# A selective-scan block with a sinusoidal branch on eight cores: two phases of 1024 tokens, warm-up states by sums, and PSUM in pairs of banks

## The chip, the cores and the metric

The kernel runs on all eight cores of one Trainium2 chip. The 16384 tokens are cut into eight runs of 2048, one for each core, and every core runs the same program. The metric is the device time in microseconds (us) of the slowest core. A core has five engines with queues of their own: PE (TensorE, matmuls), ACT (ScalarE, functions of one input), DVE (VectorE), POOL (GpSimd) and SP (SyncE, which here only issues DMAs). Work of different engines is ordered by semaphores alone; work of one engine runs in the order in which it was queued, so that an instruction that waits holds back all that stands behind it.

## What is computed

```python
xn = layernorm(x)                                   # 16384 tokens x 1024
delta = softplus(xn @ Wd.T + bd)
a_pos = softplus(a_log) + 1e-4                      # 1024 x 16 states
state = exp(-delta * a_pos) * state + delta * b_param * xn      # over tokens
y = state.sum(-1)                                   # over the 16 states
attn = y @ Wo.T + bo
real = xn @ cos(theta + theta_noise)
imag = xn @ sin(phi + phi_noise)
out = x + attn + sqrt(real**2 + imag**2)
```

## The kernel before

The recurrence over tokens is a DVE scan (`tensor_tensor_scan`): one instruction runs `state = abar * state + v` along the tokens, for 128 of the 1024 channels (a d tile, `dt`) and one of the 16 states. A core can't know the state with which its 2048 tokens begin, so it also scans the 128 tokens ahead of them as a warm-up: 2176 tokens, 17 tiles of 128, of which the first gives no output.

The tokens go in three phases of 768, 768 and 640 (`PSTART`, `PLEN`). A phase and a d tile make a unit `u` (24 units); a unit has one round of 16 scans, the first and the last unit have two (`ROUNDS`, 26 rounds, 416 scans; a scan's number is `g`, its state `n`). For each scan ACT writes `abar = exp(delta * nega)` (L857) into one of `NAB` = 4 buffers, DVE scans it against the product `v = delta * x` that lies in PSUM (L879) into one of `NGR` = 8 buffers `grot`, and PE sums the 16 states, weighted with `b_param`, by matmuls with a diagonal matrix `bdg` (L786). That sum is queued `LAG` = 5 scans later. The matrix is a mask that POOL writes (L220). ACT copies the sum to `ybf` (L800) and carries the last column of each four scans to the next phase (`gcar`, L890). Before a unit PE projects (L288), ACT makes the softplus (L301, L308) and DVE the product of `delta` and an f32 slice of x (`emit_vm`, L422), which was written to DRAM transposed (L275) and comes back by SP.

The other work is spread over the scans by hand: jobs are registered at a scan's number and go into the queues from there (`on_act`, `on_pe`, `on_dve`, `at`). `job_ln` normalizes the later token tiles: statistics on DVE (L237 to L240), normalization on POOL (L254), transposes on PE (L266), copies on ACT (L460), a cast on POOL (L467). `job_trig` makes cos and sin of the two matrices, two row blocks at a time: sums on POOL (L493), sines on ACT (L503), with a table load before and after. `emit_bo3` splits the bias in three bf16 parts by twelve POOL instructions in a row (L699 to L710). `job_ffn` has four matmul groups for each token tile (L549), squares on ACT (L565), a sum on POOL (L571), a root as Ln and Exp on ACT (L578, L580), a sum on POOL with the input (L584) and a store of this residual to DRAM. `job_out` reads it back, multiplies `ybf` with Wo (L624), copies by ACT (L641), adds on POOL (L649) and stores; for the last two tiles DVE adds instead (`evac_tail`, L663).

PSUM has eight banks of 512 f32 columns. Two products of 768 columns take three banks, the state sum one and a half, and the last three are handed out one after the other (`next_bank`) to all matmul jobs.

Of the kernel before, what the change touches and what calls it, by code (L numbers as in the profile page):

```python
# [10 lines left out]

# [26 lines left out]


ROUNDS = ([(0, 0, 0, 384), (0, 0, 384, 768)]  # L40
          + [(0, dt, 0, 768) for dt in range(1, 8)]
          + [(1, dt, 0, 768) for dt in range(8)]
          + [(2, dt, 0, 640) for dt in range(7)]
          + [(2, 7, 0, 384), (2, 7, 384, 640)])


def _build():
# [19 lines left out]
    with es:  # L67
# [4 lines left out]
        wo_bf = sbuf("wo_bf", [P, 8192], BF16)  # L72
        cos_bf = sbuf("cos_bf", [P, 8192], BF16)
        sin_bf = sbuf("sin_bf", [P, 8192], BF16)
        bdg = sbuf("bdg", [P, 2 * NST * P], BF16)
        xnbf = sbuf("xnbf", [P, NDT * TTOT], BF16)
        ybf = sbuf("ybf", [P, NYB * TP], BF16)
        x32 = sbuf("x32", [P, 2 * TP])
        delta = sbuf("delta", [P, 2 * TP])
        spe = sbuf("spe", [P, TP])  # L80
        abar = sbuf("abar", [P, NAB * TP])
        grot = sbuf("grot", [P, NGR * TP], BF16)
        xs = sbuf("xs", [P, 2 * D])
        xt = sbuf("xt", [P, 2 * D])
        wk = sbuf("wk", [P, 8 * D])
        gcar = sbuf("gcar", [P, P], BF16)
# [4 lines left out]
        tmpa = sbuf("tmpa", [P, P])  # L91
# [4 lines left out]
        rstd = sbuf("rstd", [P, NTILE])  # L96
        ps = es.enter_context(nc.psum_tensor("ps", [P, 4096], F32))
# [5 lines left out]
        Y0 = 1536  # L103
        BANK = (2560, 3072, 3584)
# [48 lines left out]
        bank_i = [0]  # L153
        bank_free = [("S", 0)] * 3
        x_free_t = [0, 0]
        xt_free = [[], []]
# [4 lines left out]
        vm_at = {}  # L161
# [3 lines left out]
        car_s = {}  # L165
        bdg_ok = {}
        unit_scan_v = {}
        unit_diag_t = {}
        yev_s = {}
        ybf_free_t = {}  # L170
        wd_ok = {}
        trig_s = {}
        wo_ok = [0]

        def next_bank():
            i = bank_i[0] % 3
# [808 lines left out]
```

How the kernel before makes its waits and increments, by code:

```python
def _build():  # L47
# [66 lines left out]
        def wait(e, s, v):  # L114
            if v is None or v <= 0:
                return
            if wm.get((e, s), 0) >= v:
                return
            wm[(e, s)] = v
            h = semh[s]
            ops[e].append(lambda eng, h=h, v=v: eng.wait_ge(h, v))
# [5 lines left out]
        def run(e, fn, inc=None, k=1):  # L127
            if inc is None:
                ops[e].append(fn)
                return None
            cnt[inc] += k
            v = cnt[inc]
            h = semh[inc]
            ops[e].append(lambda eng, fn=fn, h=h, k=k: fn(eng).then_inc(h, k))
            return v
# [762 lines left out]
            if pe_q:  # L898
                pe_go(pe_due(10 ** 9))
            while act_q and (act_q[0][0] <= now[0] + 3 or not pe_q):
                act_q.pop(0)[2]()
        for j in (15, 16):
            job_out(j, 0, 0, tail=True)
        while pe_q:
            pe_go(pe_due(10 ** 9))
        for o in range(2):
            f = cnt[f"O{o}"]
            ops["sync"].append(lambda eng, o=o, f=f: eng.wait_ge(semh[f"O{o}"], f))
        blk = es.enter_context(nc.Block())
```

## Time and profile before

| | |
|---|---|
| median of 3 runs | 744.34 us (744.31 to 745.23) |
| profiled execution | 744.95 us, span of the slowest core (core 1) 743.4 us |
| spans of the eight cores | 738.4 to 743.4 us, granted TensorE clock 0.794 to 0.824 |
| DVE, ACT, PE, POOL busy | 92%, 74%, 63%, 39% of the span |

The span goes from the first to the last instruction of a core. Busy time is given in us, the duration of one instruction in ns. An idle time in brackets stands ahead of the instruction that it preceded, with what ended it. Busy shares are means over the whole span; the stretches are read by themselves below.

### The profile page before, as it was taken

Reading aid. Unit: us, or ns where it says so; the run is one execution under the profiler, and the core shown is the slowest. Engines: PE = TensorE matmul, PEld = TensorE weight load, DVE = VectorE, ACT = ScalarE, POOL = GpSimd, SP = SyncE. Lnnn points to the kernel's source line nnn. Section 1 sums busy time; section 2 is a strip of 40 time slices with the busy share of each in tenths; the row PEclk is TensorE's granted clock in tenths of the full one; section 3 lists DMA queues with packets and bytes.
Section 4 is the critical chain, followed back from the end, with each engine's and each line's share of the span. In section 5 each row is a group of like instructions: output and inputs, shape, how many; then the busy total and the mean of one; then the engine's idle time right before and its main releaser. Section 6 shows DMA issues by size and latency. Waiting matters only on the chain.

```text
span 743.4 us, 8685 instructions; the slowest of 8 cores (738.4 to 743.4 us)
## 1 busy us (share of the span) xinstructions
PE 470.6 (63%) x2120; PEld 211.5 (28%) x2120; DVE 683.6 (92%) x512; ACT 547.2 (74%) x838; POOL 292.8 (39%) x138
## 2 busy tenths in 40 slices
PE   2555553544535656976866876767778687764592
PEld 1312220211202322432423333333334333331140
DVE  4559999999999999999999999999999999999931
ACT  3458977868878777777779787886787778877730
POOL 1751553454254872244544345231333333332030
PEclk9996665766656898889999999888889999995596
DMA  8398419854251103234143152310322313232023
GB/s 236 113 206 247 122 70 218 222 169 119 77 158 47 59 4 104 78 132 161 40 135 123 69 164 79 103 46 29 104 85 103 131 60 107 75 104 105 2 111 116
DMA packets 40081, 82.43 MB, mean 111 GB/s; under 512 B 2656, under 2 KB 20192, under 8 KB 40032
## 3 DMA queue, kind: packets, MB, share of 16 engines
q1 hardware_dynamic: 37984, 77.94, 32.4%
q0 software_dynamic: 2048, 3.93, 3.7%
q8 instruction: 19, 0.31, 0.2%
q14 instruction: 30, 0.25, 0.1%
HBM read 60.10 MB, written 25.69 MB: 115 GB/s over the span
## 4 chain that ended last, share of the span: by engine, by line
DVE 34%; PE 22%; ACT 19%; issue 19%; DMA 3%; POOL 2%; DVEq 1%; ACTq 0%; POOLq 0%; SPq 0%
DVE grot L879 30%; ACT abar L857 10%; PE ps L549 6%; PE ps L786 6%; PE ps L288 5%; PE ps L624 5%; ACT spe L301 2%; DVE ps L422 1%; ACT ybf L800 1%; DMA wk<-resd 1%; DVE bn L237 1%; DVE bn L238 1%; DMA xs<-xin 1%; DMA out<-wk 1%; ACT wk L565 1%
## 5 line engine op out<-in xcount | busy, mean ns | idle before, releaser
L879 DVE TENSOR_TENSOR_SCAN grot<-abar,gcar,ps 128x768 bf16<-128x768 f32 (+3 forms) x416 | 629.3, 1588 | 21.6 <-ACT abar L857 18.9
L857 ACT ACTIVATE abar<-delta,nega 128x768 f32<-128x768 f32 (+3 forms) x416 | 347.8, 850 | 119.4 <-DVE grot L879 116.9
L786 PE MATMUL ps<-grot,bdg 128*128 128x256 bf16 (+3 forms) x800 | 193.6, 348 | 230.6 <-DVE grot L879 163.9
L786 PEld LDWEIGHTS ps<-grot,bdg 128*128 128x128 bf16 x800 | 67.2, 102 | 350.5 <-issue 323.4
L288 PE MATMUL ps<-xnbf,wd_bf 128*128 128x384 bf16 (+1 forms) x384 | 85.2, 383 | 5.4 <-DVE xnbf L342 3.0
L254 POOL TENSOR_SCALAR xs<-xs,mv,rstd 128x1024 f32<-128x1024 f32 x11 | 44.3, 4027 | 81.4 <-DVE grot L879 73.0
L549 PE MATMUL ps<-cos_bf,xnbf 128*128 128x512 bf16 x256 | 70.0, 423 | 0.5 <-ACT wk L641 0.5
L584 POOL TENSOR_TENSOR wk<-wk 128x1024 f32<-128x1024 f32 x16 | 38.5, 2404 | 79.8 <-ACT wk L580 79.8
L549 PE MATMUL ps<-sin_bf,xnbf 128*128 128x512 bf16 x256 | 67.6, 412 | 0.0
L571 POOL TENSOR_TENSOR wk<-wk 128x1024 f32<-128x1024 f32 x16 | 38.3, 2394 | 74.2 <-ACT wk L565 74.2
L624 PE MATMUL ps<-wo_bf,ybf 128*128 128x512 bf16 x256 | 65.1, 400 | 0.0
L220 POOL TENSOR_SCALAR_AFFINE_SELECT bdg<-csts 128x2048 bf16<-128x2048 f32 x24 | 48.2, 2006 | 36.7 <-PE ps L786 33.4
L649 POOL TENSOR_TENSOR wk<-wk 128x1024 f32<-128x1024 f32 x14 | 33.0, 2355 | 67.2 <-ACT wk L641 67.2
L288 PEld LDWEIGHTS ps<-xnbf,wd_bf 128*128 128x128 bf16 x384 | 43.6, 115 | 41.6 <-issue 27.8
L493 POOL TENSOR_TENSOR wk<-wk 128x1024 f32<-128x1024 f32 x16 | 37.3, 2351 | 11.4 <-DMA wk<-thn 11.4
L565 ACT ACTIVATE wk<-ps 128x512 f32<-128x512 f32 x64 | 37.2, 582 | 4.6 <-PE ps L549 4.5
L549 PEld LDWEIGHTS ps<-cos_bf,xnbf 128*128 128x128 bf16 x256 | 26.5, 106 | 33.2 <-issue 11.1
L549 PEld LDWEIGHTS ps<-sin_bf,xnbf 128*128 128x128 bf16 x256 | 26.5, 105 | 32.2 <-issue 9.7
L624 PEld LDWEIGHTS ps<-wo_bf,ybf 128*128 128x128 bf16 x256 | 26.3, 103 | 30.2 <-issue 6.0
L301 ACT ACTIVATE spe<-ps,csts 128x384 f32<-128x384 f32 (+1 forms) x48 | 26.5, 552 | 10.8 <-PE ps L288 9.8
L467 POOL CAST xnbf<-xt 128x1024 bf16<-128x1024 f32 x11 | 11.4, 1037 | 51.4 <-ACT xt L460 34.7
L308 ACT ACTIVATE delta<-spe 128x384 f32<-128x384 f32 (+1 forms) x48 | 24.3, 507 | 4.4
(61 smaller groups left out, 314.0 us busy)
## 6 DMA issues: line engine op xcount, KB each, us to landing
wk<-xin SPq DMA_DIRECT2D x20, 512.0 KB, 6.3
resd<-wk SPq DMA_DIRECT2D x16, 512.0 KB, 3.0
wk<-resd SPq DMA_DIRECT2D x16, 512.0 KB, 4.9
out<-wk SPq DMA_DIRECT2D x14, 512.0 KB, 3.0
xs<-xin SPq DMA_DIRECT2D x13, 512.0 KB, 7.6
xnt<-xt SPq DMA_DIRECT2D x13, 512.0 KB, 3.8
x<-xnt SPq DMA_DIRECT2D x15, 384.0 KB, 7.4
wk<-tht SPq DMA_DIRECT2D x8, 512.0 KB, 9.2
```

The source lines that it names most:

```text
L220: bdg_ok[u] = ("G", pool(lambda e: e.affine_select(out=dst, in_=src, pattern=[[0, NST], [-1, P]], base=0, channel_multiplier=1, compare_op ...
L254: fn = (lambda e: e.tensor_scalar(out=src, in0=src, scalar1=mv[:, 2 * i:2 * i + 1], scalar2=rstd[:, i:i + 1], op0=ALU.subtract, op1=ALU.mult))
L288: t = run("tensor", lambda e, k=k: e.matmul(ps[:, BANK[b]:BANK[b] + c1 - c0], wd_bf[:, dt * D + k * P:dt * D + (k + 1) * P], xnbf[:, k * T ...
L301: s1 = act(lambda e: e.activation(out=spe[:, c0:c1], in_=ps[:, BANK[b]:BANK[b] + c1 - c0], func=AF.Exp, bias=bdc_s[:, dt:dt + 1]))
L549: t = run("tensor", lambda e, k=k: e.matmul(ps[:, BANK[b]:BANK[b] + 512], xnbf[:, k * TTOT + j * P:k * TTOT + (j + 1) * P], mat[:, k * D + ...
L565: s_ = act(lambda e: e.activation(out=dst[:, h * 512:(h + 1) * 512], in_=ps[:, BANK[b]:BANK[b] + 512], func=AF.Square))
L571: g = pool(lambda e: e.tensor_tensor(out=r2, in0=r2, in1=i2, op=ALU.add))
L584: g2 = pool(lambda e: e.tensor_tensor(out=r2, in0=r2, in1=wks(sl), op=ALU.add))
L624: t = run("tensor", lambda e, k=k, sl=sl: e.matmul(ps[:, BANK[b]:BANK[b] + 512], ybf[:, sl * TP + c:sl * TP + c + P], wo_bf[:, k * D + h * ...
L786: diag_t[g] = run("tensor", lambda e, x0=x0, x1=x1: e.matmul(ps[:, Y0 + x0:Y0 + x1], bdg[:, (par * NST + n) * P:(par * NST + n + 1) * P], ...
L857: exp_s[g] = act(lambda e, a=a, ln=ln, par=par, c0=c0, c1=c1, dt=dt, n=n: e.activation(out=abar[:, a:a + ln], in_=delta[:, par * TP + c0:p ...
L879: scan_v[g] = dve(lambda e, gs=gs, a=a, ln=ln, par=par, c0=c0, c1=c1, dt=dt, n=n: e.tensor_tensor_scan(out=grot[:, gs:gs + ln], data0=abar ...
```

## The change

The tokens of d tile 0 still run over the warm-up tile, but for the other seven d tiles the state behind the warm-up is now calculated without scans (`job_warm`): as the state begins at zero, it is a sum over the 128 tokens of `delta * x` times `exp(nega * D)`, where D is the sum of the later deltas. DVE forms D by one scan of 127 columns, backwards; POOL multiplies it with `nega` for 16 states at once (2048 columns), ACT takes one exponential of 2048 columns, POOL multiplies with `delta * x` and adds halves, seven times, into `gcar`. The two phases that follow have 1024 tokens each, so that there are 16 units in 20 rounds: 320 scans, most of 1024 columns. PSUM is laid out anew: one product of 1024 columns (two banks), one state sum (two banks) and two pairs of banks for all matmul jobs, each held until ACT has copied it in one instruction. There are three `abar` buffers instead of four, six `grot` buffers instead of eight, and the state sum follows three scans behind. Carries go for two states instead of four. The start handles nine token tiles instead of six and begins scanning with two. The sines go in batches of three and two row blocks, one batch after the other, and the bias split and the FFN jobs are registered when the last sines are queued. ACT's jobs are let go against an account (`act_credit`). For the last tiles the output sum is split: bias and five of eight d tiles are added to the residual ahead (`job_acc`), the other three at the end (`job_fin`).

```diff
-TP = 768
-PTILES = ((0, 6), (6, 12), (12, 17))
-NGR = 8
-NAB = 4
-LAG = 5
+TP = 1024
+PB = (128, 1152)
+PTILES = ((1, 9), (9, 17))
+NGR = 6
+NAB = 3
+LAG = 3
...
+ROUNDS = ([(0, 0, 0, 256), (0, 0, 256, 640), (0, 0, 640, 1152)]
+          + [(0, dt, 128, 1152) for dt in range(1, 8)]
+          + [(1, dt, 1152, 2176) for dt in range(7)]
+          + [(1, 7, 1152, 1664), (1, 7, 1664, 2048), (1, 7, 2048, 2176)])
...
-        Y0 = 1536
-        BANK = (2560, 3072, 3584)
+        Y0 = 1024
+        PAIR = (2048, 3072)
...
+        def take_pair():
+            i = min((i for i in range(2) if pair_free[i] is not None), key=lambda i: pair_last[i])
+            wait_all("tensor", pair_free[i])
+            pair_free[i] = None
...
+            if eng == "scalar":
+                wait("gpsimd", "S", s_r)
+                wait("gpsimd", "V", v_st)
+                g = pool(lambda e: e.tensor_scalar(
+                    out=nmr[:, i:i + 1], in0=mv[:, 2 * i:2 * i + 1], scalar1=rstd[:, i:i + 1],
+                    scalar2=-1.0, op0=ALU.mult, op1=ALU.mult))
+                wait("scalar", "G", g)
+                wait("scalar", "S", s_r)
+                return "S", act(lambda e: e.activation(
+                    out=src, in_=src, func=AF.Identity, bias=nmr[:, i:i + 1],
+                    scale=rstd[:, i:i + 1]))
...
+        def job_warm(u, step):
+            dt = u % 8
+            st = {}
+            wait("sync", xnt_ok[0][0], xnt_ok[0][1])
+            wait_all("sync", wm_last["x"])
+            st["x"] = load("LXW", wmx[:], xnt[dt, :, 0:P])
+
+            def done(b, t):
+                def sp():
+                    st["d"] = emit_softplus(dt, wmd[:], b, P, t, wm_last["d"])
+                    on_dve(now[0] + 2, later)
+                on_act(now[0] + 1, 650, sp)
+
+            def later():
+                wait("vector", "S", st["d"])
+                wait_all("vector", wm_last["s"])
+                v = dve(lambda e: e.tensor_tensor_scan(
+                    out=wms[:, P - 2::-1], data0=one1[:, 0:P - 1], data1=wmd[:, P - 1:0:-1],
+                    initial=0.0, op0=ALU.mult, op1=ALU.add))
...
+                g = pool(lambda e: e.tensor_tensor(
+                    out=E3, in0=na, in1=wms[:].unsqueeze(1).to_broadcast([P, NST, P]),
+                    op=ALU.mult))
+                gx = pool(lambda e: e.tensor_tensor(out=wmx[:], in0=wmx[:], in1=wmd[:],
+                                                    op=ALU.mult))
...
+                on_act(now[0] + 3, 1950, lambda: expo(g, gx))
+
+            def expo(g, gx):
+                wait("scalar", "G", g)
+                s = act(lambda e: e.activation(out=E, in_=E, func=AF.Exp))
+                at(now[0] + 3, lambda: reduce(s, gx))
+
+            def reduce(s, gx):
+                wait("gpsimd", "S", s)
+                wait("gpsimd", "G", gx)
+                g = pool(lambda e: e.tensor_tensor(
+                    out=E3, in0=E3, in1=wmx[:].unsqueeze(1).to_broadcast([P, NST, P]),
+                    op=ALU.mult))
+                wm_last["x"] = [("G", g)]
+                n = P // 2
+                while n >= 1:
+                    wait("gpsimd", "G", g)
+                    dst = E3[:, :, 0:n] if n > 1 else gcar[:, dt * NST:(dt + 1) * NST].unsqueeze(2)
+                    g = pool(lambda e, n=n, dst=dst: e.tensor_tensor(
+                        out=dst, in0=E3[:, :, 0:n], in1=E3[:, :, n:2 * n], op=ALU.add))
+                    n //= 2
+                warm_g[u] = g
...
+        for dt in range(1, 8):
+            s = first[dt] - 26 if dt > 1 else 23
+            at(s, lambda dt=dt, s=s: job_warm(dt, s))
...
+        cuts = (0, 3, 6, 9, 12, 14, 16)
+        at(34, lambda: job_trig([trig_jobs[a:b] for a, b in zip(cuts, cuts[1:])], 1))
+        at(86, load_wo)
+
+        def trig_end():
+            emit_bo3()
+            s0 = now[0] + 2
+            for n, j in enumerate(range(1, 17)):
+                s = s0 + ((243 - s0) * n) // 16
+                at(s, lambda j=j, s=s: job_ffn(j, s))
+
+        for n, i in enumerate(range(9, 17)):
+            s = 42 + 11 * n
+            at(s, lambda i=i, s=s: job_ln(i, s + 5, "gpsimd"))
+        for n, j in enumerate(range(1, 9)):
+            s = 166 + 9 * n
+            at(s, lambda j=j, s=s: job_out(j, s))
+        for n, j in enumerate(range(9, 17)):
+            at(254 + n, lambda j=j: job_acc_load(j))
+            if j < 16:
+                at(256 + 3 * n, lambda j=j, s=256 + 3 * n: job_acc(j, s))
...
+            while act_q and act_q[0][0] <= g and (act_credit > 0 or g >= NG):
+                fn = act_q.pop(0)
+                act_credit -= fn[3]
+                fn[2]()
...
+        b = take_pair()
+        t15 = [emit_wo(15, b, h, range(NEAR, 8), False, True) for h in range(2)]
+        for h in range(2):
+            emit_fin_dve(15, b, h, t15[h])
+        pair_free[b] = [("V", cnt["V"])]
+        b = take_pair()
+        for h in range(2):
+            t = emit_wo(16, b, h, range(8), True, True)
+            emit_fin_dve(16, b, h, t)
```

## Rows read from the trace of the kernel before

**Rows 1.** Page, busy us, share, instructions; then a group's count, busy, mean ns.
```profile
PE 470.6 (63%) x2120; PEld 211.5 (28%) x2120; DVE 683.6 (92%) x512; ACT 547.2 (74%) x838; POOL 292.8 (39%) x138
...
L879 DVE TENSOR_TENSOR_SCAN grot<-abar,gcar,ps 128x768 bf16<-128x768 f32 (+3 forms) x416 | 629.3, 1588 | 21.6 <-ACT abar L857 18.9
```
**Rows 2.** Stretches: length, busy PE, PEld, DVE, ACT, POOL, clock, DMA, GB/s.
```profile
77.00:690.00 613.00, 402.43 (x1846) 178.67 (x1843) 608.35 (x406) 484.76 (x713) 255.27 (x114) 0.82 0.33 103
...
300.00:400.00 100.00, 75.25 (x364) 35.17 (x363) 99.63 (x68) 79.48 (x124) 44.39 (x19) 0.94 0.31 102
```
**Rows 3.** Waits of DVE from 77 to 690: us in total, times, longest.
```profile
DVE grot L879 <- ACT abar L857: 2.4, 3, 1.7
```
**Rows 4.** Groups by form on DVE: count, busy us, mean ns, idle before.
```profile
L879 DVE TENSOR_TENSOR_SCAN grot<-abar,gcar,ps 128x768 bf16<-128x768 f32 x240 | 412.3, 1792 | 2.8 <-ACT abar L857 1.7 <-ACT gcar L890 1.1
...
L879 DVE TENSOR_TENSOR_SCAN grot<-abar,gcar,ps 128x384 bf16<-128x384 f32 x48 | 44.4, 997 | 14.6 <-ACT abar L857 13.1 <-ACT gcar L890 1.4
...
L879 DVE TENSOR_TENSOR_SCAN grot<-abar,gcar,ps 128x256 bf16<-128x256 f32 x16 | 10.7, 737 | 3.4 <-ACT abar L857 3.4
...
L238 DVE BATCH_NORM_STATS2 bn<-xs 128x6 f32<-128x512 f32 x13 | 8.8, 678 | 0.0
```
**Rows 5.** The same on ACT: the exponentials.
```profile
L857 ACT ACTIVATE abar<-delta,nega 128x768 f32<-128x768 f32 x240 | 221.1, 932 | 81.1 <-DVE grot L879 80.8
...
L857 ACT ACTIVATE abar<-delta,nega 128x256 f32<-128x256 f32 x16 | 7.8, 505 | 1.7 <-DVE grot L879 1.4
```
**Rows 6.** The same on POOL: masks, normalizations, sums.
```profile
L220 POOL TENSOR_SCALAR_AFFINE_SELECT bdg<-csts 128x2048 bf16<-128x2048 f32 x24 | 48.2, 2006 | 36.7 <-PE ps L786 33.4 <-DMA csts<-cst 3.2
L254 POOL TENSOR_SCALAR xs<-xs,mv,rstd 128x1024 f32<-128x1024 f32 x11 | 44.3, 4027 | 81.4 <-DVE grot L879 73.0 <-ACT rstd L248 8.4
...
L493 POOL TENSOR_TENSOR wk<-wk 128x1024 f32<-128x1024 f32 x16 | 37.3, 2351 | 11.4 <-DMA wk<-thn 11.4
```
**Rows 7.** Timeline of ACT around a batch of sines: start us, us, instruction.
```profile
86.60 1.28 ACT L503 ACT_TABLE_LOAD   x1
87.89 2.19 ACT L503 ACTIVATE cos_bf<-wk,epsc 128x1024 bf16<-128x1024 f32 x2
...
91.40 1.76 ACT L857 ACTIVATE abar<-delta,nega 128x768 f32<-128x768 f32 x2
```
**Rows 8.** Timeline of the first scans on DVE, and the second projection on PE.
```profile
29.78 1.92 DVE L879 TENSOR_TENSOR_SCAN grot<-abar,gcar,ps 128x384 bf16<-128x384 f32 x2 [1.81 <-ACT abar L857]
35.04 1.92 DVE L879 TENSOR_TENSOR_SCAN grot<-abar,gcar,ps 128x384 bf16<-128x384 f32 x2 [3.34 <-ACT abar L857]
44.68 9.16 DVE L879 TENSOR_TENSOR_SCAN grot<-abar,gcar,ps 128x384 bf16<-128x384 f32 x10 [7.72 <-ACT abar L857]
...
39.85 2.72 PE L288 MATMUL ps<-xnbf,wd_bf 128*128 128x384 bf16 x8 [2.34 <-POOL xnbf L342]
```
**Rows 9.** Timeline of POOL: the first and the last of the bias split's twelve.
```profile
243.39 1.04 POOL L699 CAST bo<-wk 128x1024 bf16<-128x1024 f32 x1 [7.48 <-DMA wk<-bo]
...
267.66 1.04 POOL L710 CAST bo<-wk 128x1024 bf16<-128x1024 f32 x1
```
**Rows 10.** Timeline: two products on DVE, and the POOL sum beside the second.
```profile
305.87 0.94 DVE L422 TENSOR_TENSOR ps<-delta,x 128x768 f32<-128x768 f32 x1
...
276.13 2.54 DVE L422 TENSOR_TENSOR ps<-delta,x 128x768 f32<-128x768 f32 x1
...
275.49 2.35 POOL L584 TENSOR_TENSOR wk<-wk 128x1024 f32<-128x1024 f32 x1 [2.51 <-ACT wk L580]
```
**Rows 11.** Timeline of the end: the last scan and the last addition on DVE.
```profile
716.14 0.75 DVE L879 TENSOR_TENSOR_SCAN grot<-abar,gcar,ps 128x256 bf16<-128x256 f32 x1 [0.20 <-ACT abar L857]
...
740.30 0.69 DVE L663 TENSOR_TENSOR wk<-ps,wk 128x512 f32<-128x512 f32 x1 [2.20 <-DMA out<-wk]
```

More of the change, by code:

```diff
@@ new lines, in done @@
+            def done(b, t):
+                before = [("V", vm_ok[u - 2]), ("S", unit_exp_s[u - 2])] if u >= 2 else []
+                dst = delta[:, dslot(u, t0, t0 + TP)]
+                def sp():
+                    delta_ok[u] = emit_softplus(u % 8, dst, b, TP, t, before)
+                on_act(now[0] + 1, 2100, sp)
+            pair_job(step, 4096, [lambda b, h=h: emit_wd(u, b, h * 512, t0 + h * 512,
+                                                         t0 + (h + 1) * 512) for h in range(2)],
+                     done, 1)
@@ L534, in ring_next, with job_ffn @@
             return r, sl, load(f"LW{sl}", wks(sl), src)
[L536 removed]
+        def job_ffn(j, step):
             par = j % 2
@@ L675, in job_out, with done, evac @@
-            for h in range(2):
-                on_pe(step + h * every, 4608, lambda h=h: unit(h))
+                return emit_wo(j, b, h, range(8), True, True)
+            def done(b, t):
+                out0_t.append(t)
+                on_act(now[0] + 1, 1100, lambda: evac(b, t))
+            def evac(b, t):
+                r, sl, l = st["r"]
+                o, s_e = evac_o(b, t)
+                g = put_out(o, s_e, j, wks(sl), f"LW{sl}", l)
+                ring_free[r] = [("G", g)]
+            pair_job(step, 4608, [lambda b, h=h: part(b, h) for h in range(2)], done)
@@ new lines, in job_acc_load, with job_acc, done, evac @@
+        def job_acc_load(j):
+            assert ffn_done[0] == 16 and len(out0_t) == 8
+            wait_all("sync", a_free(j))
+            wait("sync", res_ok[j][0], res_ok[j][1])
+            acc[j] = (ASEM[j], load(ASEM[j], ASL[j], resd[(j - 1) * P:j * P, :]))
+        def job_acc(j, step):
+            def done(b, t):
+                on_act(now[0] + 1, 1100, lambda: evac(b, t))
+            def evac(b, t):
+                o, s_e = evac_o(b, t)
+                wait("gpsimd", "S", s_e)
+                wait("gpsimd", acc[j][0], acc[j][1])
+                g = pool(lambda e: e.tensor_tensor(
+                    out=ASL[j], in0=ASL[j], in1=wks(OS[o]), op=ALU.add))
+                acc[j] = ("G", g)
+                o_free[o] = [("G", g)]
+            pair_job(step, 3072, [lambda b, h=h: emit_wo(j, b, h, range(NEAR), True, True)
+                                  for h in range(2)], done)
```

894 lines of the change are left out of this document (478 added, 416 removed).

## The prediction

> **What bounds the kernel now.** I read the busy totals first: VectorE (DVE) works 683.6 of 743.4 us, ScalarE (ACT) 547.2, GpSimd (POOL) 292.8, and 629.3 us of DVE's time are the 416 scans [rows 1]. Then the stretches: from 77 to 690 us DVE is busy for 608.35 of 613 us [rows 2], and all that its scans waited there for ACT is 2.4 us [rows 3]. So the middle is one row of scans with no holes, and whatever ACT, POOL and TensorE (PE) do is hidden as long as they feed it in time. The rest of the span lies at the ends: the first scan starts at 29.78 us, and until the run that begins at 44.68 us there are long pauses behind it [rows 8]; at the end the last scan is over at 716.9 us and the program 26.5 us later [rows 11]. Time can come from fewer or longer scans, from the two ends, and it can be lost by holes in the middle.
>
> **The price of a scan.** Back to back a scan of 768 columns takes 412.3/240 = 1.718 us, of 384 takes 0.925, of 256 takes 0.669 [rows 4]: 2.05 ns a column and some 0.14 us for each instruction. From this line, 1024 columns take 2.243, 512 take 1.19, 128 take 0.41 us (estimates). The list of rounds after the change has, for each of the 16 states, one scan of 256, 384 and 512 (d tile 0, first phase), fourteen of 1024, and 512, 384, 128 for the last d tile: 16 x (2.784 + 31.40 + 2.525) = 587 us against 629. That is 42 us less: 7 x 128 x 16 columns are no longer scanned (29 us) and 96 instructions fall away (13 us). This follows from the code and I hold it for safe.
>
> **What DVE does besides.** A statistics step is two passes of 0.68 us [rows 4] and a merge that I put at 0.2: 1.57. The product delta times x took 0.94 us for 768 columns when nothing disturbed it [rows 10], so 1.2 for 1024. The seven warm-up scans of 127 columns, 0.4 each, take the place of 14336 scanned columns; ACT still takes the same number of exponentials, but POOL now forms the products and the sums.
>
> **The start, to the first scan: 27 us (24 to 31).** Two tiles instead of three must be ready before the first softplus, which takes one statistics, normalize, transpose and copy step from the chain; but the statistics of tiles 2 to 4, ACT's own normalization of tile 3 and the copy of tile 2 are now put in front of the first scan. I take 3 us of 29.8.
>
> **Unit 0 (48 scans): 74 us.** Scans 44.5, six statistics 9.4, seven small products 2.1, two warm-up scans 0.8: 57. To this come waits. ACT's queue holds copies that wait for PE, PE waits for POOL's normalizations, and every exponential is behind them. The kernel before shows this with pauses of 1.8, 3.3 and 7.7 us before its first, third and fifth scan; it waited there for the projection at 39.85 us [rows 8]. The change has six tiles to feed instead of three, two projections instead of one, the first warm-up and the first three sines in this stretch, and with three exponential buffers and scans of 0.67 us ACT may be late by only 3 x 0.669 - 2 x 0.5 = 1 us. I follow the queue and find about 4 us at the second projection, 4 at the third, 4 at the first warm-up exponential (it waits for a POOL product of 4.7 us), 5 at the first sines: 17 (8 to 26).
>
> **Units 1 to 7 (112 scans): 302 us.** Scans 251, products 8.4, statistics of seven tiles 11, five warm-up scans 2: 273. Three things may make holes.
> (a) Sines. A batch of two holds ACT from 86.60 to 91.40 us, 4.8 us with two table loads [rows 7]. With four buffers DVE does not notice: 4 x 1.718 - 2 x 0.93 = 5.0 us of lead [rows 4, 5]. After the change a batch of three takes 4.8 + 1.1 = 5.9 us and the lead is 3 x 2.243 - 2 x 1.146 = 4.4 (1024 columns by ACT's 0.83 ns a column, rows of 768 and 256 [rows 5]): 1.5 us a batch, 0.4 for a batch of two, five batches here, with the carries and evacuations in between 6 us (2 to 15). In the trace the first sine starts at 87.89, straight behind its load of 1.28 us [rows 7]. The Trainium skill (ScalarE: Activation LUTs, What ACT_TABLE_LOAD costs) states 1.28 us for the load and a drain of about 1.38 more, some 2.66 in all; by the page each batch would cost 2.8 us more and this term 20 instead of 6, but the trace shows no such drain, and it decides.
> (b) The shared port. The product of 768 columns took 2.54 us at 276.13, and its excess ends with the POOL addition that ran from 275.49 to 277.84 [rows 10]: a DVE instruction with both inputs in SBUF stood still until POOL's ended. The scans have one input in PSUM and show nothing of it (412.3/240 on a busy POOL as on an idle one). The Trainium skill (SBUF - State Buffer, Who interferes with whom) says the same as a rule, the second to start is blocked until the first ends. The change raises POOL's two-input work to about 60% of this stretch and puts a second such DVE instruction (the warm-up scan) into each unit. Twelve meetings with a mean rest of 0.75 us: 9 us (0 to 25).
> (c) POOL's queue. A warm-up is a product of 2048 elements (2 x 2.35 [rows 6] = 4.7), a small one, another of 2048, and seven halving sums of 2048 elements together, 5.5: some 15.5 us (bounds: 14.3 by elements alone; 26 if these strided forms, which no row shows, run like the normalization, 4.03 against 2.35 us for 1024 [rows 6]). Over the stretch I count six warm-ups less a start 88, thirteen trig sums 31, eight normalizations 32 and casts 8, seven masks at 2.0 14, the bias split 24, seven FFN tiles 33: 230 us, 84% of 273. That fits on the mean, but not around the bias split. It ran from 243.39 to 268.7 us in one piece [rows 9]. The change issues it when the last sines are done, near scan 98; queued behind it on POOL are a mask, the normalization of tile 14, the product of warm-up 6 and the first FFN sum. ACT waits in its queue for the warm-up product and the FFN sum, with all later exponentials behind; PE waits for the normalization, with the state sums of later scans behind. Between scans 98 and 134 POOL has 11 + 24 + 12 + 31 + 6 + 4 + 19 = 107 us to do and DVE 89. So 18 us are missing, of which a lead can take some: 14 us (0 to 25).
> Together 273 + 6 + 9 + 14 = 302.
>
> **Units 8 to 14: 265 us.** 251 + 8.4, the port 3, other waits 2 (262 to 272). PE, 75 of 100 us busy in the densest stretch [rows 2], has three scans' time in hand, so that two bank pairs instead of three banks cost nothing here. If that cover is gone, see rival three.
>
> **Unit 15: 45 us.** Scans 40.4, product 1.2. For 128 columns ACT's exponential (0.4) is as long as the scan and the output copies come on top: 4 us (42 to 50).
>
> **The tail: 10 us instead of 26.5.** The residual rows of the last tiles are loaded and five eighths of the output sums of all but the last are done ahead, and each half has a place of its own to be stored from, so that the last additions no longer stand behind a store, as the one at 740.30 us does, or a load [rows 11]. What remains is the last state sums, one copy, nine matmuls for each half, one addition of 0.69 us and the store, which ends 2.4 us after the addition, as before [rows 11]: 10 (8 to 14).
>
> **Sum.** 27 + 74 + 302 + 265 + 45 + 10 = 723 us of span. The profiled execution took 744.95 us around a span of 743.4, 1.5 more, and lies 0.6 over the median of the runs (744.34). So 724.5 us, 2.7% less than before.
>
> **The rivals.** One: the waits are absorbed. The hand-followed queue counts each wait alone; if it was too strict, unit 0 loses 8, the port and the split nothing, the sines 6: 27 + 65 + 279 + 262 + 43 + 9 + 1.5 = 687, with something left over some 695. For it: the trace before absorbed its own bias split. Against it: there nothing else was on POOL.
> Two, slower: POOL becomes the bound of units 1 to 7. The place is the seven halving sums; if a warm-up costs 24 us or more, POOL needs 230 + 6 x 8.5 = 281 us or more, over DVE's 273, and no lead helps. At 26 POOL has 293, and as ACT, PE and POOL wait for each other in turn a further 40 us of holes come to it: units 1 to 7 take 333, the sum 755. Against it: proportion to elements in the rows of POOL's sums.
> Three: the pairs. A job holds two banks from its first matmul to ACT's copy, and PE stands in order. If ACT is late, PE and with it the state sums are late, and the ring has six places instead of eight. At 0.5 us for each of some 40 pair jobs in units 8 to 14 this gives 20 us: about 744, no change to speak of.
>
> **How the numbers follow.** Forecast (708 to 742) 0.55; rival one 0.2; rival two 0.17; rival three 0.08, half of it faster than before by over 0.2% and the other half within it. A measurement of this kernel tells some 0.2% (1.5 us) from no change. Faster 0.78, same 0.05, slower 0.17. The range goes from 700, which leaves out most of rival one's lower half, to 752, which leaves out rival two's worse half.
>
> **What would show it.** Scans of 1024 at 2.24 us and 587 us of scans: the first step. The first scan near 27 and the first of 1024 near 101 us: the start. POOL products of 2048 at 4.7, a warm-up at 15.5 us: (c); a hole of DVE behind the bias split of over 10 us: its term; products of 1024 above 1.2 us beside POOL sums: (b). Last scan to end 10 us: the tail. I am wrong if POOL's strided sums are slow, if the holes lie elsewhere, or if DVE stays over 97% busy from the first scan on.

## The result: slower, 756.1 us, and the profile after

The changed kernel took 756.12 us (median, 755.66 to 756.26) against 744.79 for the kernel before: ratio 1.0148 (95% interval 1.013 to 1.0165). Forecast were 724.5 us and "faster", with a range of 700 to 752. Both the direction and the range were wrong.

The profiled execution took 756.1 us around a span of 754.1. Its page, busy time and instructions for each engine, to be read against [rows 1], and DVE's waits for ACT over the whole span (us, times, longest):

```profile
PE 474.6 (63%) x1800; PEld 190.3 (25%) x1800; DVE 666.3 (88%) x420; ACT 519.2 (69%) x664; POOL 382.5 (51%) x209
...
DVE grot L1115 <- ACT abar L1085: 33.6, 10, 18.4
DVE grot L1115 <- ACT gcar L1127: 28.9, 18, 4.0
```

The same two waits over the whole span of the kernel before:

```profile
DVE grot L879 <- ACT abar L857: 18.9, 11, 7.7
DVE grot L879 <- ACT gcar L890: 2.5, 3, 1.4
```

ACT has less to do than before (519 against 547 us), and yet DVE's scans now wait for it for 62 us in place of 21. So ACT does not have too much to do; the largest of these waits, read below, shows it standing still with ready work behind it. The groups of DVE by form, to be read against [rows 4] (count, busy us, mean ns, idle before):

```profile
L1115 DVE TENSOR_TENSOR_SCAN grot<-abar,gcar,ps 128x1024 bf16<-128x1024 f32 x224 | 504.9, 2324 | 30.6 <-ACT abar L1085 18.6 <-ACT gcar L1127 10.2 <-DVE ps L493 0.5
L493 DVE TENSOR_TENSOR ps<-delta,x 128x1024 f32<-128x1024 f32 x15 | 31.2, 2081 | 1.6
L532 DVE TENSOR_TENSOR_SCAN wms<-one,wmd 128x127 f32<-128x127 f32 x7 | 7.3, 1042 | 0.0
L406 DVE TENSOR_TENSOR ps<-delta,sin_f 128x128 f32<-128x128 f32 x4 | 5.2, 1364 | 0.0
```

The scans did what was said: 504.9/224 = 2.254 us for 1024 columns, all 320 together 590.9 us instead of 629.3. But the fifteen products cost 2.08 us each on the mean, where one that nothing disturbs takes 1.23, and the warm-up scan 1.04 instead of 0.40. An undisturbed product, and the slowest one with the POOL product beside it:

```profile
112.08 1.23 DVE L493 TENSOR_TENSOR ps<-delta,x 128x1024 f32<-128x1024 f32 x1
...
351.38 4.35 DVE L493 TENSOR_TENSOR ps<-delta,x 128x1024 f32<-128x1024 f32 x1
...
350.09 4.55 POOL L558 TENSOR_TENSOR wk<-wk,wmx 128x2048 f32<-128x2048 f32 x1
```

The stretches, cut at the first scan, the product of unit 1, the product of unit 8, the product of unit 15 and the end of the last scan (length, then busy us of PE, PEld, DVE, ACT, POOL, then clock, DMA share, GB/s), to be read against [rows 2]:

```profile
27.22:112.08 84.86, 40.23 (x146) 19.65 (x145) 62.24 (x75) 55.94 (x109) 47.83 (x32) 0.83 0.47 132
112.08:429.86 317.78, 186.93 (x673) 71.85 (x672) 286.57 (x146) 225.13 (x280) 224.08 (x123) 0.72 0.37 110
429.86:692.76 262.90, 198.75 (x826) 77.70 (x823) 261.36 (x120) 193.44 (x186) 90.00 (x39) 0.94 0.28 95
692.76:742.74 49.98, 31.87 (x97) 10.84 (x97) 41.33 (x49) 34.31 (x72) 16.67 (x8) 0.71 0.13 54
```

| part | forecast | measured |
|---|---|---|
| start to first scan | 27 | 27.2 |
| unit 0 | 74 | 84.9 |
| units 1 to 7 | 302 | 317.8 |
| units 8 to 14 | 265 | 262.9 |
| unit 15 | 45 | 50.0 |
| last scan to end | 10 | 11.4 |
| span | 723 | 754.1 |

DVE's idle time is length less busy: 22.6 us in unit 0, 31.2 in units 1 to 7, 1.5 in units 8 to 14, 8.7 in unit 15. From the first scan to the end of the last the kernel before needed 716.90 - 29.78 = 687.1 us [rows 8, 11], the changed one 715.5: 28.4 more, although its scans are 38.4 shorter. The start gives 2.6 back, the tail 26.5 - 11.4 = 15.1, which leaves 28.4 - 2.6 - 15.1 = 10.7, the difference of the spans.

The largest single hole, on DVE, ACT, PE and POOL in turn (start, us, instruction, idle time before it and what ended it), with the bias split that answers to [rows 9]:

```profile
288.12 2.35 DVE L1115 TENSOR_TENSOR_SCAN grot<-abar,gcar,ps 128x1024 bf16<-128x1024 f32 x1 [18.45 <-ACT abar L1085]
...
285.30 1.02 ACT L608 ACTIVATE xt<-ps 128x1024 f32<-128x1024 f32 x1 [21.73 <-PE ps L307]
...
282.35 1.09 PE L307 MATMUL ps<-csts,xs 128*128 128x128 f32 x4 [24.69 <-POOL xs L297]
...
241.89 1.04 POOL L907 CAST bo<-wk 128x1024 bf16<-128x1024 f32 x1 [6.14 <-DMA wk<-bo]
...
266.41 1.04 POOL L918 CAST bo<-wk 128x1024 bf16<-128x1024 f32 x1
267.42 4.49 POOL L558 TENSOR_TENSOR wk<-wk,wmx 128x2048 f32<-128x2048 f32 x1
272.05 6.03 POOL L566 TENSOR_TENSOR wk<-wk 128x1024 f32<-128x1024 f32 x6
278.22 0.21 POOL L566 TENSOR_TENSOR gcar<-wk 128x16 f32<-128x16 f32 x1
278.42 3.78 POOL L297 TENSOR_SCALAR xs<-xs,mv,rstd 128x1024 f32<-128x1024 f32 x1
```

Read it upwards: POOL's normalization of a tile (278.42) stands behind the split and a warm-up; PE stands for it with the transposes, ACT stands for PE with the copy of that tile, and DVE runs out of exponentials. Ahead of the split POOL's queue had also stood for 6.14 us, for the load of the bias. The kernel before ran the same split from 243.39 to 268.7 [rows 9] without a hole: no tile stood behind it there. POOL had normalized the last tile of its second phase at 219.29, and the next one came at 318.73:

```profile
219.29 4.46 POOL L254 TENSOR_SCALAR xs<-xs,mv,rstd 128x1024 f32<-128x1024 f32 x1 [8.46 <-DVE grot L879]
```

### The profile page after: what moved, and what is told of

Same layout as the page of the kernel before. It is cut to its first block, busy times and chain, and to the rows that moved or that the text cites. A ratio compares the mean times of both kernels' runs of the same rounds, so it can differ in the third digit from the quotient of the medians.

```text
span 754.1 us, 7320 instructions; the slowest of 8 cores (750.6 to 754.1 us)
## 1 busy us (share of the span) xinstructions
PE 474.6 (63%) x1800; PEld 190.3 (25%) x1800; DVE 666.3 (88%) x420; ACT 519.2 (69%) x664; POOL 382.5 (51%) x209
## 3 DMA queue, kind: packets, MB, share of 16 engines
q0 software_dynamic: 2048, 3.93, 3.3%
## 4 chain that ended last, share of the span: by engine, by line
DVE 31%; issue 20%; PE 15%; ACT 14%; POOL 11%; DMA 7%; SPq 1%; DVEq 0%; ACTq 0%; POOLq 0%
DVE grot L1115 27%; ACT abar L1085 7%; PE ps L769 5%; PE ps L326 4%; POOL wk L642 3%; DMA wk<-phn 3%; PE ps L1034 3%; PE ps L701 2%; DVE ps L493 2%; ACT wk L717 2%; DMA wk<-thn 2%; PE ps L307 1%; POOL wk L903 1%; DMA wk<-xin 1%; POOL wk L541 1%
## 5 line engine op out<-in xcount | busy, mean ns | idle before, releaser
L1115 DVE TENSOR_TENSOR_SCAN grot<-abar,gcar,ps 128x1024 bf16<-128x1024 f32 (+4 forms) x320 | 590.9, 1912 | 64.8 <-ACT abar L1085 33.6
L1085 ACT ACTIVATE abar<-delta,nega 128x1024 f32<-128x1024 f32 (+4 forms) x320 | 308.1, 977 | 107.2 <-DVE grot L1115 105.3
L1034 PE MATMUL ps<-grot,bdg 128*128 128x512 bf16 (+2 forms) x544 | 188.7, 429 | 227.2 <-DVE grot L1115 203.2
L1034 PEld LDWEIGHTS ps<-grot,bdg 128*128 128x128 bf16 x544 | 45.4, 101 | 349.0 <-issue 333.8
L326 PE MATMUL ps<-xnbf,wd_bf 128*128 128x512 bf16 (+3 forms) x320 | 81.3, 414 | 5.1 <-POOL xnbf L382 4.2
L769 PE MATMUL ps<-wo_f,ybf_f 128*128 128x512 bf16 x256 | 72.5, 429 | 0.0
L701 PE MATMUL ps<-cos_f,xnbf 128*128 128x512 bf16 x256 | 72.2, 439 | 0.0
L701 PE MATMUL ps<-sin_f,xnbf 128*128 128x512 bf16 x256 | 61.3, 385 | 0.0
L566 POOL TENSOR_TENSOR wk<-wk 128x1024 f32<-128x1024 f32 (+5 forms) x42 | 39.9, 949 | 6.4 <-POOL wk L566 0.5
L717 ACT ACTIVATE wk<-ps 128x1024 f32<-128x1024 f32 x32 | 32.3, 1010 | 14.4 <-PE ps L701 14.4
L558 POOL TENSOR_TENSOR wk<-wk,wmx 128x2048 f32<-128x2048 f32 x7 | 32.0, 4568 | 1.3 <-ACT wk L552 1.3
L493 DVE TENSOR_TENSOR ps<-delta,x 128x1024 f32<-128x1024 f32 x15 | 31.2, 2081 | 1.6
```

The lines of the kernel that those rows point to most:

```text
L326: t = run("tensor", lambda e, k=k: e.matmul(ps[:, PAIR[b] + c:PAIR[b] + c + t1 - t0], wd_bf[:, dt * D + k * P:dt * D + (k + 1) * P], xnbf[ ...
L493: vm_ok[u] = dve(lambda e: e.tensor_tensor(out=ps[:, 0:TP], in0=delta[:, sl], in1=x32[:, sl], op=ALU.mult))
L566: g = pool(lambda e, n=n, dst=dst: e.tensor_tensor(out=dst, in0=E3[:, :, 0:n], in1=E3[:, :, n:2 * n], op=ALU.add))
L701: t = run("tensor", lambda e, k=k: e.matmul(ps[:, PAIR[b] + h * 512:PAIR[b] + (h + 1) * 512], xnbf[:, k * TTOT + j * P:k * TTOT + (j + 1) ...
L717: s_ = act(lambda e: e.activation(out=dst, in_=ps[:, PAIR[b]:PAIR[b] + D], func=AF.Square))
L769: t = run("tensor", lambda e, k=k, sl=sl: e.matmul(dst, ybf[:, sl * TP + c:sl * TP + c + P], wo_bf[:, k * D + h * 512:k * D + (h + 1) * 51 ...
```

## The experiments

The main theory: the time went to waits inside the in-order queues of ACT, PE and POOL (a hole of 18 us behind the split, some 20 in unit 0) and to the port that DVE and POOL share. The rival theories were the warm-up as such, the shorter lead of three exponentials, and POOL as the bound. Each ratio is to the kernel before, run beside it on the same chip (medians of 744.38 to 745.61 us), so that times of two chips compare to about 1 us. TensorE's granted clock was not varied by a run; from 112 to 300 us it was 0.69 before and 0.65 after, and DVE was idle there for 3.2 and 29.0 us, so the clock alone doesn't make the holes. The pairs of banks, the shorter ring of `grot` and the state sums three scans behind were not varied either.

**The bias split spread out** (`e1_split_spread`). One of the twelve operations every second scan, from scan 140, in other buffers, with the load of the bias issued three scans ahead.

```diff
         def trig_end():
-            emit_bo3()
...
+        at(137, emit_bo3)
...
+                if n + 1 < len(todo):
+                    at(now[0] + 2, lambda: go(n + 1))
```

> The twelve POOL instructions of the bias split are no longer issued in one piece near scan 98 but one at a time, one every second scan from scan 140 on, on three buffers that are free by then; nothing is left out. Theory A (POOL's queue holds ACT and PE): the DVE hole of 18.45 us at 269.7 us goes, the product at 244 us that waits for one of these instructions falls from 3.35 to about 1.3 us, nothing else changes: 756 - 20 = 736 us (732 to 741). Rival (POOL is full in that stretch in any case, so the hole only moves): 750 us or more, with a new hole of over 10 us between scans 98 and 160.

Measured: 731.93 us, ratio 0.9835 (0.9806 to 0.9865). Units 1 to 7, to be read against their stretch above:

```profile
111.17:405.55 294.38, 183.74 (x674) 69.94 (x673) 282.63 (x146) 225.79 (x280) 223.44 (x123) 0.75 0.45 117
```

They took 294.4 instead of 317.8 us, with 11.8 us of idle time on DVE instead of 31.2. So moving this one step, which splits 1024 numbers once, turns the change from slower into faster. The gain of 24 is more than the hole of 18.45, as DVE was also busy for 3.9 us less: the product of unit 4, for one, no longer met the split's additions (1.78 instead of 3.35 us).

**The split in one piece, but later** (`e9_split_late`): as above, with the twelve operations in a row.

```diff
-                    at(now[0] + 2, lambda: go(n + 1))
+                    go(n + 1)
```

> The bias split stays in one piece of about 25 us on POOL, as in the changed kernel, but is issued at scan 140, when the last tile of the second phase is normalized and the last warm-up summed; it works in other buffers, as in the spread version. Theory (the hole comes from what is queued behind the split: a tile's normalization, for whose transposes PE stands and for whose copy ACT stands, with all later exponentials behind): nothing of that kind is behind it here, as in the kernel before, so the hole of 18.45 us goes and the time is near that of the spread version, 731.9: 734 (730 to 738). Rival (a POOL blocked for 25 us is enough, as ACT also waits for the sums of two squares): a hole of 8 us or more at the new place, 740 to 750.

Measured: 732.75 us, ratio 0.9832 (0.9803 to 0.9861). POOL is blocked for 25 us as before, and DVE beside it goes on. The first and the last operation on POOL, and DVE:

```profile
359.55 1.03 POOL L901 CAST bo<-xs 128x1024 bf16<-128x1024 f32 x1
...
383.26 1.04 POOL L901 CAST bo<-xt 128x1024 bf16<-128x1024 f32 x1
384.25 2.35 POOL L722 TENSOR_TENSOR wk<-wk 128x1024 f32<-128x1024 f32 x1
...
371.63 18.01 DVE L1118 TENSOR_TENSOR_SCAN grot<-abar,gcar,ps 128x1024 bf16<-128x1024 f32 x8 [0.17 <-DVE ps L493]
390.95 4.58 DVE L1118 TENSOR_TENSOR_SCAN grot<-abar,gcar,ps 128x1024 bf16<-128x1024 f32 x2 [1.31 <-ACT gcar L1130]
```

All that is left of the hole is 1.31 us. This long blockage of POOL cost next to nothing by itself; the other one cost what was queued behind it and had others waiting.

**The warm-up left out** (`e2_no_warm`): the states of d tiles 1 to 7 start from zero. POOL works 282.6 instead of 382.5 us.

```diff
-            at(s, lambda dt=dt, s=s: job_warm(dt, s))
+            pass
```

> The seven warm-up sums are left out whole (projection, scan of 127 columns, products, exponential, sums); the seven d tiles begin from zero, so that part of the result is not computed. It gives what the warm-up costs all in, against the some 29 us of scanned columns that it replaces. Theory A (its price is POOL's time, through the shared port and through POOL's queue): the scans of 127 columns (7 us) go, the waiting of the products for the port (some 16 us) nearly all goes, the hole at the bias split falls from 18 to about 5 us, one hole of 3 us in unit 0 goes: 756 - 40 = 716 us (708 to 724). Rival B (the loss is ACT's, by three exponential buffers for scans of 1024 columns): only the scans and the port's waiting go, 735 us.

Measured: 731.69 us, ratio 0.9832 (0.9793 to 0.9872): 24 us less than the changed kernel, outside theory A's range and near the rival's number. Most of it is DVE's own time, 22.2 us less (644.1 against 666.3: the scans of 127 columns and the port); the rival's reason, three buffers, is tested by itself below. The hole behind the split stayed, at 16.12 us:

```profile
266.97 4.58 DVE L1115 TENSOR_TENSOR_SCAN grot<-abar,gcar,ps 128x1024 bf16<-128x1024 f32 x2 [16.12 <-ACT gcar L1127]
...
264.80 1.02 ACT L608 ACTIVATE xt<-ps 128x1024 f32<-128x1024 f32 x1 [20.78 <-PE ps L307]
```

It is the same copy (L608) that holds ACT. My forecast had named the warm-up product and an FFN sum as what ACT would wait for, beside the normalization for which PE waits; the normalization alone is enough.

**The split spread and the warm-up left out** (`e7_spread_no_warm`): both edits above.

> The bias split spread as before (731.9 us), and the warm-up of the seven d tiles left out, so that their states start from zero; everything else stays. Theory: the two costs are separate, the split's hole of 18 us and the warm-ups' 24 (seven short scans 7, the port's excess on products about 14, waits on their exponentials the rest), so the sum of both gains comes: 708 (704 to 713). Rival (one stretch of waits is counted twice): 715 or more.

Measured: 712.89 us, ratio 0.9563 (0.9544 to 0.9582), at the upper edge of the theory. With the split out of the way the warm-ups cost 731.9 - 712.9 = 19 us; they save 7 x 128 x 16 scanned columns, 29 us by the forecast.

**Four exponential buffers** (`e3_four_abar`), for which `x32` is shortened and four small tiles lie in a part of `ybf`.

```diff
-NAB = 3
+NAB = 4
```

> Four buffers for the exponentials instead of three, room made by laying the small warm-up tiles into a part of the output buffer that is not used until unit 8; carries stay three scans behind. Rival B (three buffers are too few): the five holes behind the batches of sines (9.2 us together) go, the holes of unit 0 (22 us) shrink by 10, those of unit 15 by 2, that of the split by 2: 733 us (728 to 738). Theory A (ACT stands waiting for POOL and PE, a buffer more helps by one scan at each place): 756 - 8 = 748 us (743 to 752).

Measured: 752.23 us, ratio 1.0108 (1.0079 to 1.0138). This is just above theory A's range. One buffer more gives 4 us, so the lead lost with the fourth buffer is not the main cause; the hole behind the split is 20.9 us here.

**The warm-up's sums held back** (`e4_sums_after_product`): POOL multiplies and adds a warm-up only when DVE has done the product of the unit before.

```diff
+                wait("gpsimd", "V", vm_ok[u - 1])
                 g = pool(lambda e: e.tensor_tensor(
                     out=E3, in0=E3, in1=wmx[:].unsqueeze(1).to_broadcast([P, NST, P]),
```

> The second product and the halving sums of each warm-up on POOL wait until DVE's product of the unit before is done, and are queued one scan behind it; nothing is left out. Theory C (shared port: a DVE instruction with two inputs in SBUF stands still while a POOL instruction runs): the products of units 3, 5 and 6 fall from 2.65, 4.01 and 4.35 to about 1.3 us, the four small products of unit 0 from 5.2 to 1.2: 756 - 11 = 745 us (741 to 749). Rival (the long products are slow for another reason, or the sums then collide with something else): 754 to 760 us and products as before.

Measured: 750.66 us, ratio 1.0087 (1.0056 to 1.0118), between theory and rival. DVE's busy time fell by 15.7 us (666.3 to 650.6), so the meetings at the port did cost that much DVE time; the products fell from 31.2 to 21.8 us. But only 5.5 us arrived at the end. The rest came back as waits for ACT: 75.5 us in place of 62.5. In unit 0 DVE was idle for 29.7 us instead of 22.6, and the hole of 18.45 became two, of 12.30 and 10.10.

**Both, spread and held back** (`e6_spread_and_sums`).

> Two edits at once that were measured alone: the bias split done one operation every second scan (731.9 us), and each warm-up's sums put behind the product of the unit before (750.7 us, where DVE's busy time fell by 15.7 us but the program gained only 5.5, because the holes around the bias split grew by about 10). Theory (the shared port costs its full time once no hole is there to take it): the excess of the products and warm-up scans, about 15 us, goes, less 2 that the trigonometric sums keep: 719 (715 to 723). Rival (ACT's and POOL's queue limits this stretch anyway and hands saved DVE time back as waits): as before 5.5 us or less, 726 to 732.

Measured: 728.61 us, ratio 0.9774 (0.9754 to 0.9793): 3.3 us below the spread version (4.5 by the ratios, as the two ran on different chips), in the rival's range. But what the rival says holds for unit 0 alone: there DVE was busy for 56.1 us instead of the 62.0 of the spread version, and the unit still took 85.8 us (85.1). In units 1 to 7 DVE was busy for 4.9 us less, and 4.5 of them arrived (289.9 against 294.4). The reason is to be seen in unit 0: DVE's four small products there, 5.20 us in the changed kernel, take 0.88, and the exponential of the fourth scan after them then comes 4.39 us late, as ACT is held by PE (L1034 in the changed kernel) at that time, whose state sum stands behind the 16 matmuls of unit 1's projection (81.42 to 87.19 us in this run). The changed kernel, and this one:

```profile
82.01 5.20 DVE L406 TENSOR_TENSOR ps<-delta,sin_f 128x128 f32<-128x128 f32 x4
...
79.78 4.51 POOL L558 TENSOR_TENSOR wk<-wk,wmx 128x2048 f32<-128x2048 f32 x1 [1.26 <-ACT wk L552]
84.44 2.42 POOL L566 TENSOR_TENSOR wk<-wk 128x1024 f32<-128x1024 f32 x1
...
87.64 0.49 ACT L1052 ACTIVATE ybf_f<-ps 128x384 bf16<-128x384 f32 x1 [4.63 <-PE ps L1034]
```

```profile
81.81 0.88 DVE L406 TENSOR_TENSOR ps<-delta,sin_f 128x128 f32<-128x128 f32 x4
...
90.81 7.14 DVE L1119 TENSOR_TENSOR_SCAN grot<-abar,gcar,ps 128x512 bf16<-128x512 f32 x6 [4.39 <-ACT abar L1089]
```

Two waits lay side by side there, and taking the one away uncovers the other.

**The order in unit 0** (`e5_start_order`): steps that ACT has to wait for go a few scans later.

```diff
-        at(1, lambda: st_norm(4, "gpsimd"))
+        at(3, lambda: st_norm(4, "gpsimd"))
...
-        at(8, lambda: st_wd(256, 640))
+        at(12, lambda: st_wd(256, 640))
...
-            at(f, lambda u=u, f=f: job_wd(u, f))
+            at(f, lambda u=u, f=f: job_wd(u, f + 4 if u == 1 else f))
```

> Only the order in which unit 0's work is queued changes: the scale factors of tiles 4, 5 and 7 go to ACT one or two scans later, the second projection four scans later, the first warm-up exponential two scans later, unit 1's projection four scans later. Theory (queue order): the first scan at 27.2 and the first product of unit 1 at 112.1 are 84.9 us apart, of which DVE is idle 22.5; on ACT's list of waits in this stretch stand the statistics with 6.7 us, the second projection with 4.6, the state sum with 4.6 and the warm-up product with 2.4, and each stands ahead of exponentials that were ready to go. With the order changed unit 0 takes about 75 us and the program 746 (742 to 750). Rival (the chain of tiles through POOL, PE and ACT is the limit itself): the same waits come back a few scans later, unit 0 keeps at least 82 us and the program stays at 753 or more.

Measured: 749.65 us, ratio 1.0056 (1.0036 to 1.0076). Unit 0 took 103.86 - 26.18 = 77.7 instead of 84.9 us, so most of the forecast gain came, and 6.5 us of it reached the end; the hole behind the split grew to 23.28. But it did not come by the theory: DVE's idle time in unit 0 fell from 22.6 to 21.6 us only. Its busy time fell from 62.2 to 56.1, as the four small products now missed POOL's sums (0.88 instead of 5.20 us) and a warm-up scan took 0.98 instead of 2.41. That the number came so near was luck.

**All four edits** (`e8_all_edits`): spread, held back, the order of unit 0, and the copies of the last output sums two scans later in ACT's queue (`job_fin`, `now[0] + 3` in place of 1).

> The spread bias split, the sums behind the products, the new order in unit 0, and the copies of the last output sums two scans later in ACT's queue, together. Theory: 719 for the first two, 10 less for unit 0, and of the holes of unit 15 (8.4 us) about 4: 705 (699 to 712). Rival (edits share their gains): 715 to 725. Below 725 in either case, so faster than the kernel before by over 2.5%.

Measured: 715.16 us, ratio 0.9591 (0.9575 to 0.9607): faster than both kernels, but at the lower edge of the rival, so the edits do share their gains. The stretches, cut as above:

```profile
26.82:104.47 77.65, 38.17 (x146) 18.94 (x145) 55.82 (x75) 55.92 (x109) 47.95 (x32) 0.72 0.53 147
104.47:393.47 289.00, 180.63 (x670) 69.05 (x669) 277.89 (x146) 224.98 (x279) 219.93 (x123) 0.76 0.40 119
393.47:656.62 263.15, 195.31 (x829) 76.67 (x827) 261.69 (x120) 194.49 (x186) 90.52 (x40) 0.95 0.29 97
656.62:703.39 46.77, 29.47 (x97) 10.28 (x97) 41.13 (x49) 34.48 (x72) 16.66 (x8) 0.74 0.14 57
```

ACT and POOL do in units 1 to 7 what they did in the changed kernel (225 and 220 against 225 and 224 us), and the stretch is 29 us shorter: 20 us of idle time and 9 of DVE's busy time, by order alone. But 21.8 us of idle time remain in unit 0, nearly as many as there were (22.6). What went there is DVE's time at the port, 6.4 us, as in `e5_start_order`; the waits changed places.

**The warm-up left out of that** (`e11_all_no_warm`): the split spread, the order of unit 0 and the later copies.

> The spread bias split, the new order in unit 0 and the later copies of the last output sums, with the warm-up of the seven d tiles left out, so that their states start from zero. It shows what the warm-ups still cost when their sums are kept away from the products. The kernel with the warm-ups takes 715.2. Theory (a fixed price: seven scans of 0.4 and the rest of the port 2.9 + 1.7, and seven exponentials of 1.9 us on ACT in the stretch where ACT is late): 703 (699 to 707). Rival (with the queue in order ACT hides the exponentials, so that only DVE's own 5 to 8 us are left): 707 to 711.

Measured: 702.94 us, ratio 0.9432 (0.9405 to 0.9459). As the theory had it: even where its sums are kept off the products, the warm-up costs 12 us. DVE's own time is 7.8 of them (651.5 against 643.7 us busy).

**Sines later** (`e10b_sines_later`): all four edits, and the sines four instead of two scans behind their sums (which come one scan sooner), unit 1's softplus four behind its matmuls. A first form (`e10_sines_later`), in which the sums stayed where they were, gave no time.

```diff
-                on_act(now[0] + 2, 2600 + 1100 * len(jobs), lambda: sines(gs))
+                on_act(now[0] + 4, 2600 + 1100 * len(jobs), lambda: sines(gs))
```

> The kernel with all four edits (715.2 us) and two more of the same kind: the sines stand four instead of two scans behind the sums that they read, and unit 1's softplus four scans behind its matmuls. In the trace of the four edits ACT stood ahead of the sines for POOL's sums by 0.81, 1.02 and 1.14, 0.81 and 1.14 us in the first three batches, and ahead of unit 1's softplus for PE by 3.51. Theory (a wait in ACT's queue is paid for in full where it comes with a batch of sines, as the lead of three exponentials is used up by the batch): 3 to 4 us of the holes of 4.35, 3.90 and 2.77 go, and 3 of that of 3.89: 709 (706 to 712). Rival (the batch itself with its two table loads is what makes the holes, and the softplus only waits later): 713 to 716.

Measured: 719.49 us, ratio 0.964 (0.9612 to 0.9669), with executions from 716.89 to 720.63: no better than without it. Of the 4 us by which it is worse only a part is the edit's. In the profiled execution cores 4 (shown here) and 5 took 719.1 and 718.5 us at granted clocks of 0.791 and 0.777, the other six 712.4 to 715.0 at 0.807 to 0.830; without the edit all eight took 710.3 to 713.6. On all eight cores units 1 to 7 took 291.3 to 292.6 us instead of 288.8 to 290.3, while unit 0 became some 1 us shorter. Where the edit aims, the theory mostly held: the holes of 3.90 and 2.77 us became 1.63 and none, that of 3.89 became 1.20, that of 4.35 grew to 5.47, and a scan of unit 2 that came at 153.81 came at 147.43. But one batch now fell right behind a warm-up's exponential and a tile's copy:

```profile
176.29 1.91 ACT L552 ACTIVATE wk<-wk 128x2048 f32<-128x2048 f32 x1 [2.23 <-POOL wk L541]
178.11 1.01 ACT L609 ACTIVATE xt<-ps 128x1024 f32<-128x1024 f32 x1
179.01 1.14 ACT L1089 ACTIVATE abar<-delta,nega 128x1024 f32<-128x1024 f32 x1
180.17 1.28 ACT L655 ACT_TABLE_LOAD   x1
181.46 2.95 ACT L655 ACTIVATE sin_f<-wk 128x1024 bf16<-128x1024 f32 x3
...
186.97 4.58 DVE L1119 TENSOR_TENSOR_SCAN grot<-abar,gcar,ps 128x1024 bf16<-128x1024 f32 x2 [4.37 <-ACT gcar L1131]
```

That hole, 4.37 or 4.38 us on every core, and others at 247.82 (3.23), 410.03 (1.88) and 299.42 (1.69) took it back. Moving one job moves all that follow it.

## Why the prediction was wrong, step by step

**The scans: right.** 590.9 us against 587; 2.254 for 1024 columns against 2.243.

**Start and tail: right.** 27.2 against 27, and 11.4 against 10; the last addition is over at 751.67, the span 2.4 us later, as before [rows 11].

**Units 8 to 14: right, and rival three false.** 262.9 against 265 us, with 1.5 us of idle time: pairs of banks cost nothing there. In units 0 to 7 no run tells what they cost.

**Unit 0: the term of 17 us for waits, and a term that was missing.** DVE was idle for 22.6 us. The places were those forecast (second projection, unit 1's projection, warm-up, first sines), and also the scale factors of tiles 4, 5 and 7, for which ACT waited behind DVE's statistics. On top of that the four small products and a warm-up scan lost 4.3 + 2.0 us at the port (5.20 against 0.88, 2.41 against 0.40); I had counted meetings only from unit 1 on and put them at nothing here. That ACT's order made the waits is not shown: with other orders the stretch became 7 us shorter, but by what was lost at the port, and 21.6 and 21.8 us of idle time stayed in another distribution. What would empty it stays open.

**Units 1 to 7: the right mechanisms, each sized too small.** Less its 31.2 us of idle time and 14 at the port the stretch took 273 us, as forecast. The port: 11.5 us on the products and 2.5 on the warm-up scans, 14 instead of 9. It did not come in twelve small meetings but in seven, most of them longer, up to 3.1 us above a product's 1.23. The Trainium skill (SBUF - State Buffer, Who interferes with whom) has the second to start blocked until the first ends, and the rows at 82 us agree: the four products that began at 82.01, beside a POOL product, were over at 87.21, just behind the POOL sum that ended at 86.86. That the scans are free of it can't be read from the mean that I gave, but from the runs: 224 scans took 504.9 us with POOL busy for 382.5, and 504.4 with 282.6 (`e2_no_warm`). Taking 15.7 us of DVE's busy time away gained 5.5 us with the hole of the split in place, and taking 10.5 away gained 3.3 without it (662.4 to 651.9). The split: 18.45 us in one hole instead of 14, with the chain as forecast but for its last link, and 24 us when it was taken away; its bounds held it (0 to 25). The sines and the rest: holes of 3.88, 2.76, 1.51, 1.04 and 0.82 and many small ones, 31.2 - 18.45 = 12.8 instead of 6. ACT waited ahead of the sines for POOL's sums, which the forecast had not priced. A table load took 1.28 us (98.96), and its sine began at 100.26. The Trainium skill (ScalarE: Activation LUTs, What ACT_TABLE_LOAD costs) has a drain of 1.38 us more; the trace again shows none.

**Rival two: the time right by luck, the mechanism false.** It gave 755, near what was measured. But a warm-up's seven sums took 2.58 + 1.38 + 0.73 + 0.45 + 0.32 + 0.24 + 0.21 = 5.9 us, the whole warm-up on POOL some 15, as forecast, and POOL was busy for 224 of 318 us (70%) in units 1 to 7. With nearly as much work on POOL (223 us) they took 294.4 when only the split was moved. POOL was late, not full.

**Which step failed.** The four loss terms that I added up (17 for unit 0, 29 for units 1 to 7, 5 for units 8 to 14, 4 for unit 15: 55 us) came to 28.9 + 45.2 + 1.9 + 8.7 = 85 (idle time and port; in units 8 to 14 what is left of 262.9 after 112 scans and seven products of 1.23), while no gain was overrated by more than 4 us. So the losses were sized too small, by 30 us. In the forecast's own terms: the waits of unit 0 came to 22.6 instead of 17 and its port to 6.3 instead of nothing; in units 1 to 7 the split came to 18.45 instead of 14 (24 when it was moved), the port to 14 instead of 9, sines and the rest to 12.8 instead of 6; unit 15 lost 8.7 instead of 4; only units 8 to 14 came out lower. The split decided the sign, as without its hole the change takes 731.9 us and is faster. The break-even lay 20 us above the forecast.

Each term was sized by itself, and the range was drawn as if some would come out high and others low. That one cause made them high together is a guess that no run shows: moving the split shows POOL's queue late in front of PE and ACT as the cause of 24 us, the port is another cause, and in unit 15 POOL was busy for 16.67 of 50 us only. I gave "slower" only to POOL being full.

## What to carry to other kernels

A long job on an engine off the critical path costs what stands behind it in its queue and has in-order engines waiting for it: before such a job is placed, list the next three instructions behind it and who waits for each, and put it where that list is empty (here 24 us for one move). Terms of loss can come out high together, as six of seven did here; add their upper bounds too, not only their middles, when asking whether the sum can change sign. And count on no full refund for a wait that is removed: look first for what is late beside it (in unit 0 nothing of 5.9 us arrived, in units 1 to 7 4.5 of 4.9).

## What the runs showed of the hardware that I had not expected

POOL's products of 2048 columns took 3.61 us where both operands are repeated (`nega` over the columns, the sums of delta over the states) and 4.57 where one is (`wmx`), against two sums of 1024 plain columns at 2.35. The halving sums, strided, stay nearly in proportion to their columns down to 256 (means of 2.58, 1.38, 0.73 us) and then flatten, to 0.21 for 16. The longest of them took 2.35 us undisturbed (163.14), as a plain sum does, and 3.14 beside a DVE product (354.79), so POOL loses time at the port too. A DVE product of 128 columns, 0.29 us when undisturbed, is held at the port like a large one.
